# Later planned start times for the routing steps of all but the last batch row

## The chip, the cores and the metric

One Trainium2 chip, one of its cores. The metric is device time in microseconds (us) of one execution, as a median of runs. The engines are TensorE (PE; PEld is its weight load), VectorE (DVE), ScalarE (ACT), GpSimd (POOL) and SyncE (SP), each with a queue of its own that is worked through in the order of the program.

## The reference

A decoder of four layers on x of shape (4, 512, 128): four batch rows of 512 tokens. Each layer is an attention, a cross attention and a feed-forward part, each with a residual sum and a layer norm. The feed-forward parts of layers 1 to 3 are mixtures of experts with 8, 16 and 31 experts, of which a token takes the best 1, 2 and 3. Cut to the part that the change touches (layer 1; layers 2 and 3 take the best 2 and 3 in the same way):

```python
def _L1_ffn_ref(x, Wr, br, W1, b1, W2, b2):
...
    xt = x.reshape(-1, Hd)
    logits = xt @ Wr + br
    probs = jax.nn.softmax(logits, axis=-1)
    gate = jnp.max(probs, axis=-1)
    idx = jnp.argmax(probs, axis=-1)
    h1 = jnp.maximum(jnp.einsum('th,ehf->etf', xt, W1) + b1[:, None, :], 0.0)
    ye = jnp.einsum('etf,efh->eth', h1, W2) + b2[:, None, :]
    onehot = jax.nn.one_hot(idx, n_exp, dtype=xt.dtype)
    y = jnp.einsum('te,eth->th', onehot, ye) * gate[:, None]
    return y.reshape(B, S, Hd)
```

The layers call such parts in order; the whole ends, after layer 3's experts, with a layer norm whose result is the output.

## The kernel before, in words

The kernel runs as a sequence of stages with a barrier of all engines after each: a stage of attention jobs (`segment`) for layers 0 and 1 that ends with the routing of layer 1, the experts of layer 1 (`routed_experts`), a stage for layer 2 that ends with its routing, the experts of layer 2, the group attention of layer 3 (`group_attention`), a stage with the cross attention of layer 3 and its routing, the experts of layer 3. Stages 1, 2 and 3 below mean the three that end with a routing.

In such a stage each of the four batch rows is a chain of jobs, and the rows are interleaved. An attention job splits queries and keys into parts (POOL, some on DVE), moves them (SP queue), takes the maximum of each row of scores (`max`, PE then DVE), then exponentials (`exp`, PE then ACT), multiplies by the values (`values`, PE), copies (`o_copy`, ACT), turns (`gather`, PE) and divides (`share`, DVE), multiplies by the output weights (`out`, PE), and normalises (`post_a` on DVE, `root` on POOL, `post_b` on DVE). `back` (PE) and `back_evac` (ACT) turn the result for the next job.

The last job of a batch row is its routing (`route`, from line 252). Its steps, with their lines in the profile:

- `logits` (PE, L1702 and L1708): the tokens times the router's weights, into a PSUM bank
- `pick_a` (DVE, L2003 and L2005): maximum and shift; frees the bank
- `soft` (ACT, L1777): exponential
- `pick_b` (DVE, L1172 to L1202): softmax and best experts
- `ranks` (PE, L1209 to L1213): for each token, how many before it took the same expert, into a PSUM bank
- `slots` (DVE, L1229 to L1279): each token's place in the sorted list; frees the bank after its first five instructions
- `pages` (DVE, L1286 to L1317): bookkeeping for the next row, and the gates
- `stage` (POOL, L1138 and L1139) and `label` (POOL, L1147): build the rows that are sent
- `scatter` (POOL, L1155): 4, 8 or 12 indirect DMAs a row (stages 1, 2, 3) that send the tokens to their places; those of the last row go at the beginning of the experts' stage

What waits for what stands in `needs` (from line 384). Within a row each step needs the one before. Across rows, `pick_a` needs `pages` of the row routed before, and `pick_b` its `label`; `stage` waits for earlier scatters where its buffer is used again. `self.routes` lists the routing jobs in the order of the rows, and the last one is `self.routes[-1]`.

The order of the instructions on each engine is laid down when the program is built, by `Plan.count` (from line 655): a model of the engines that goes forward in time. For each engine, `first_of` (line 695) goes through the waiting items and takes the one that can begin earliest; between items less than 0.12 us apart, the one with the earlier rough due time. `ready` (line 681) says when an item can begin: the end of the last thing that it needs, plus a small hop. The item's end is its start plus a length from `length` or `passes`; it goes into `ended`, from which later items take their start. Only the order leaves this model: on the chip the engines wait for semaphores, never for a time.

Two things in the model matter here besides the order. Two PSUM banks (`psA` and `psB`) are shared by all small products: `values`, `gather`, `turn`, `out`, `back`, `rows`, `q`, `k`, `v`, `logits`, `ranks`. An item that opens a bank begins when one is free, and the item that closes it frees it. And where the model sees PE idle, it lays fillers in front of the next item: matmuls of constants, each counted as 0.22 us at full clock, as many as fit into the gap:

```python
if begin < window + W:
    length = 0.22 / clock
    if at - begin < (0.8 if fills == 0 else 0.3) + length or not closed or not self.order["PE"]:
        break
    fills, begin, active = fills + 1, begin + length, active + length
```

On the chip a filler is a matmul of 512 columns at L1597 (the task `fill`, line 1593). A block of them waits until the bank that it writes is free, and then runs whole.

Of the kernel before, what the change touches and what calls it, by code (L numbers as in the profile page):

```python
# [149 lines left out]


OPENS = ("q", "k", "v", "rq", "rk", "rows", "gather", "turn", "out", "back", "hidden", "logits", "ranks")


def pair_and_half(c, g, j):
# [29 lines left out]
class Plan:  # L185
# [347 lines left out]
    def opens(self, item):  # L533

        task, x = item[0:2]
        if task == "values":
            return item[2] == 0 and (item[3] == 0 or not x.job.att.split_values)
        return task in OPENS or (task == "local" and x.att.local)

# [115 lines left out]
    def count(self):  # L655
# [22 lines left out]
        def hop(a, b):  # L678
            return 0.0 if a == "ISSUED" else 0.06 if a == b else 0.26 if a == "PE" else 0.1

        def ready(engine, item):

            if (engine, item) not in begin_at:
                if any(a not in ended for a in after[engine, item]):
                    return None
                begin_at[engine, item] = max([ended[a] + hop(a[0], engine) for a in after[engine, item]], default=0.0)
            at = begin_at[engine, item]
            if item[0] == "root" and self.roots.get((item[1], item[2])) != rooted:
                return None
            if engine == "PE" and self.opens(item):  # L690
                unused = [f for f in bank_free if f is not None]
                at = max(at, min(unused)) if unused else None
            return at

        def first_of(engine):

            found = None
            for i, item in enumerate(waiting[engine]):
                at = ready(engine, item)
                if at is None:  # L700
                    continue
                at = max(at, free[engine])
                if found is None or at < found[0] - 0.12:
                    found = (at, i)
                if found[0] <= free[engine]:
                    break
            return found

        while any(waiting.values()):
# [3 lines left out]
            item = waiting[engine].pop(i)  # L713
# [2182 lines left out]
```

How the kernel before makes its waits and increments, by code:

```python
def since(eng, sem, n):  # L78
    if n > 0:
        eng.wait_ge(sem, n)
# [827 lines left out]
            @block.sync  # L909
# [2 lines left out]
                sp.dma_start(mask_f, io["masks"]).then_inc(loads, 16)  # L912
                sp.dma_start(mask_q_i, io["mask_q"]).then_inc(loads, 16)
                sp.dma_start(mask_k_i, io["mask_k"]).then_inc(loads, 16)
                sp.dma_start(w_q8_i, io["w_q8"]).then_inc(loads, 16)
                sp.dma_start(e_b2[:], io["e_b2"]).then_inc(loads, 16)
                sp.dma_start(ctxT[:], io["ctxT"]).then_inc(loads, 16)
                sp.dma_start(pack[:, 0:FIRST_W], io["pack"][:, 0:FIRST_W]).then_inc(loads, 16)
                for b in range(B):
                    sp.dma_start(xt[:, b], io["x"].rearrange("b (t p) d -> p b t d", p=P)[:, b]).then_inc(loads, 16)
                sp.wait_ge(cast, 3)
                for hb in range(2):
                    for k in range(K_SLOTS):
                        sp.dma_start(k_stack[64 * hb + R_BIAS:64 * hb + R_MAX, k],
                                     zeros_bf[:].unsqueeze(1).to_broadcast([3, H // 2, S])).then_inc(zeroed, 16)
                    for k in range(C_SLOTS):
                        sp.dma_start(kc_stack[64 * hb + R_BIAS:64 * hb + R_MAX, k],
                                     zeros_bf[:, 0:SC].unsqueeze(1).to_broadcast([3, H // 2, SC])).then_inc(zeroed, 16)
                sp.wait_ge(zeroed, 16 * 2 * (K_SLOTS + C_SLOTS))
                sp.wait_ge(loads, 16 * 12)
```

## Time and profile before

| what | us |
|---|---|
| three runs | 2500.33, 2488.06, 2477.15 |
| median | 2488.06 |
| the profiled execution, its own time | 2486.54 |
| its span, from the first to the last instruction | 2484.6 |
| PE busy in it | 2100.0 (85%) |
| DVE busy | 1537.5 (62%) |
| ACT busy | 1161.9 (47%) |
| POOL busy | 607.7 (24%) |

The mean granted clock of PE over the span is 0.892 of full speed. All rows of the profile come from the one profiled execution; its time is the span and 1.9 us around it. A time like 2302.05 counts from the start of the span. In the rows, L1597 is a line of the kernel; what stands before the arrow is written, what stands behind it is read; x49 is the number of instructions merged into the row. An idle time in brackets is that of the engine ahead of the row, with the instruction that ended it.

### The profile page before, as it was taken

The page shows a single profiled execution, that of the slowest core. Times are in us where ns is not written, and L with a number is a line of the kernel's source. Part 1 is how long each engine was busy: PE and PEld are TensorE (multiplying, and loading weights), DVE is VectorE, ACT ScalarE, POOL GpSimd, SP SyncE. Part 2 cuts the span into 40 slices and gives each one's busy share as a digit, 9 for nine tenths or more (in the row PEclk, how much of TensorE's full clock was granted, in tenths as well). Part 3 has the DMA queues.
Part 4 walks back from the last instruction along what each step waited for, and adds up shares of the span by engine and source line. Part 5 has one row for each costly group of instructions (what it writes and reads, how often), then busy time and mean ns, then how long its engine had stood idle before and what let it go on. Part 6 is the DMA issues. An engine that isn't in the chain of part 4 may idle for free. (4 is left out here: it accounts for less than half of the span.)

```text
span 2484.6 us, 44836 instructions
## 1 busy us (share of the span) xinstructions
PE 2100.0 (85%) x15577; PEld 1056.6 (43%) x15608; DVE 1537.5 (62%) x3533; ACT 1161.9 (47%) x2248; POOL 607.7 (24%) x951
## 2 busy tenths in 40 slices
PE   4799999997799999886999999888596998788482
PEld 1133355443323334473555444443494344334362
DVE  5678766657888855546566655545366776447445
ACT  1377765572167765231465566662143443151141
POOL 4102102113421102243121111214241000215563
PEclk8799999898889999986898989888797999898696
DMA  4500111110101100071111000100492000100374
GB/s 147 191 27 27 28 40 31 29 30 1 49 16 30 41 18 17 14 250 54 37 32 34 23 22 12 34 22 27 161 342 78 1 1 1 45 17 27 87 196 146
DMA packets 135676, 148.34 MB, mean 60 GB/s; under 512 B 30033, under 2 KB 120593, under 8 KB 134174
## 3 DMA queue, kind: packets, MB, share of 16 engines
q1 hardware_dynamic: 97374, 100.77, 13.7%
q10 hardware_dynamic: 30272, 28.60, 3.6%
q0 software_dynamic: 7808, 16.10, 1.8%
q8 instruction: 127, 2.08, 0.4%
q14 instruction: 95, 0.78, 0.1%
HBM read 72.42 MB, written 26.99 MB: 40 GB/s over the span
## 5 line engine op out<-in xcount | busy, mean ns | idle before, releaser
L1896 DVE TENSOR_REDUCE maxima<-psM 128x2 f32<-128x1024 f32 (+4 forms) x640 | 678.1, 1081 | 349.0 <-PE psM L1544 131.1
L1755 ACT ACTIVATE probs<-psE 128x512 f32<-128x512 f32 (+2 forms) x1248 | 699.6, 584 | 408.1 <-PE psE L1567 190.9
L1567 PE MATMUL psE<-q_stack,k_stack 53*128 53x512 bf16 (+3 forms) x1152 | 372.1, 360 | 44.5 <-ACT probs L1755 35.1
L1544 PE MATMUL psM<-k_stack,q_stack 51*128 51x512 bf16 (+3 forms) x1280 | 353.4, 351 | 9.2 <-DVE maxima L1896 5.9
L1567 PEld LDWEIGHTS psE<-q_stack,k_stack 53*128 53x128 bf16 x1152 | 98.0, 94 | 242.1 <-ACT probs L1755 155.3
L2464 POOL DMA_INDIRECT by_token<-probs,y_slot x148 | 141.7, 958 | 130.2 <-DVE probs L2408 113.8
L1544 PEld LDWEIGHTS psM<-k_stack,q_stack 51*128 51x128 bf16 x1280 | 102.7, 98 | 165.4 <-issue 89.4
L1474 PE MATMUL psM<-masks_bf,ident_bf 64*128 64x128 bf16 (+2 forms) x832 | 156.1, 270 | 5.2 <-DMA k_stack<-k_parts 5.1
L1474 PE MATMUL psE<-masks_bf,ident_bf 64*128 64x128 bf16 (+2 forms) x960 | 156.2, 248 | 0.0
L2082 POOL TENSOR_SCALAR pool_t<-mean_var 128x4 f32<-128x4 f32 x60 | 14.9, 248 | 576.4 <-DVE mean_var L1820 572.5
L1587 PE MATMUL psB<-probs,values 128*32 128x256 f32 (+3 forms) x1728 | 154.3, 429 | 1.4 <-ACT probs L1755 0.9
L1587 PE MATMUL psA<-probs,values 128*32 128x256 f32 (+3 forms) x1600 | 149.1, 445 | 2.8 <-ACT probs L1755 1.7
L2352 ACT COPY probs<-psE 128x128 f32<-128x128 f32 x148 | 39.2, 265 | 172.3 <-PE psE L2286 169.4
L1060 POOL CAST k_parts<-work 128x512 bf16<-128x512 f32 (+2 forms) x29 | 12.5, 433 | 404.1 <-issue 238.7
L1567 PE MATMUL psE<-q_stack,kc_stack 53*77 53x512 bf16 x256 | 98.0, 437 | 13.2 <-ACT probs L1755 12.1
L1474 PEld LDWEIGHTS psE<-masks_bf,ident_bf 64*128 64x128 bf16 x960 | 93.9, 98 | 28.4 <-issue 3.8
L2286 PE MATMUL psE<-pack,probs 128*128 128x128 f32 x148 | 45.2, 306 | 71.8 <-DMA probs<-sorted 71.6
L1060 POOL CAST q_parts<-work 128x512 bf16<-128x512 f32 x36 | 22.1, 613 | 340.6 <-DVE work L1850 201.5
L1597 PE MATMUL psB<-masks_bf,ident_bf 128*128 128x512 bf16 x356 | 91.5, 412 | 15.2 <-DVE ot L1929 8.1
L1597 PE MATMUL psA<-masks_bf,ident_bf 128*128 128x512 bf16 x329 | 85.2, 412 | 12.3 <-DVE yt L1963 4.2
L1474 PEld LDWEIGHTS psM<-masks_bf,ident_bf 64*128 64x128 bf16 x832 | 81.2, 101 | 28.4 <-issue 14.9
L2404 DVE TENSOR_SCALAR y_slot<-probs,pack 128x1 int32<-128x1 int32 x148 | 31.7, 214 | 87.0 <-PE psA L2311 47.7
(508 smaller groups left out, 3736.4 us busy)
## 6 DMA issues: line engine op xcount, KB each, us to landing
q_stack<-q_parts SPq DMA_DIRECT2D x432, 64.0 KB
values<-experts_dram SPq DMA_DIRECT2D x40, 514.0 KB, 4.9
q_stack<-experts_dram SPq DMA_DIRECT2D x79, 128.5 KB, 3.2
k_stack<-k_parts SPq DMA_DIRECT2D x156, 64.0 KB
probs<-sorted ACTq DMA_DIRECT2D x148, 65.0 KB, 4.6
hid<-experts_dram SPq DMA_DIRECT2D x15, 514.0 KB, 4.8
work<-experts_dram SPq DMA_DIRECT2D x15, 514.0 KB, 4.8
sorted<-hid ACTq DMA_DIRECT2D x7, 1024.0 KB, 10.7
```

Of the source, the lines that this page charges most:

```text
L1060: me.mark(engine.tensor_copy(out[:, 0, 0:n], src[:, 0:n]))
L1474: last = nc.tensor.matmul(view, ident_bf[lo:lo + 64, side, 0:view.shape[0]], both[lo:lo + 64, side, at:at + wide].unsqueeze(1) .to_broadca ...
L1544: out, len(heads), keys, lo, max_mask(c, t), lambda i, to, start, stop: nc.tensor.matmul(to, q_stack[lo:lo + R_MAX, job.a % Q_SLOTS, pair_ ...
L1567: lambda h, to, start, stop: nc.tensor.matmul(to, ks[lo:lo + R_END, pairs[h], k * P:k * P + c.kn], q_stack[lo:lo + R_END, job.a % Q_SLOTS, ...
L1587: last = nc.tensor.matmul(x_bank[b][32 * j:32 * j + 32, q0:q1], vs[:, k, 2 * pair + hb, :], probs[:, (e.key0 + k) % 2, j, q0:q1], start=k ...
L1597: nc.tensor.matmul(x_bank[b][:, :], ident_bf[:, 0, :], masks_bf[:, 0, 0:S], start=True, stop=True)
L1755: nc.scalar.activation(probs[0:c.kn, m % 2, heads[0]:heads[-1] + 1, q0:S], psE[0:c.kn, n % 2, 0:len(heads) * (S - q0)].rearrange("p (h q) ...
L1896: nc.vector.tensor_reduce(top, psM[:, at:at + len(banks), 0:per * keys].rearrange("p b (h k) -> p b h k", h=per), AX_X, ALU.max, negate=Tr ...
L2286: nc.tensor.transpose(psE[:, i % 2, 0:P], x_in[:, i % X_SLOTS, 0:D], ident).then_inc(t_full, 1)
L2352: nc.scalar.copy(x_turned[:, i % 2], psE[:, i % 2, 0:P]).then_inc(t_taken, 1)
L2404: me.mark(nc.vector.tensor_scalar(y_slot[:, i % Y_SLOTS, :], x_in[:, i % X_SLOTS, D + 1:D + 2].bitcast(I32), col("ids", i % (B * QT), i % ...
L2464: nc.gpsimd.indirect_dma_start(by_token, bass.IndirectOffsetOnAxis(ap=y_slot[:, i % Y_SLOTS, :], axis=0), y_out[:, i % Y_SLOTS], None).the ...
```

## The change

Nine steps of a routing job, if it is not the last one of its stage, are counted by the model as ready 3.0 us later than what they need: `logits`, `pick_a`, `soft`, `pick_b`, `ranks`, `slots`, `pages`, `label` and `scatter`. `stage` is not among them, nor is any step of an attention. No instruction of a step changes, and no wait on the chip.

```diff
--- before.py
+++ after.py
@@ -150,6 +150,8 @@
 
 
 OPENS = ("q", "k", "v", "rq", "rk", "rows", "gather", "turn", "out", "back", "hidden", "logits", "ranks")
+LATER = ("logits", "pick_a", "soft", "pick_b", "ranks", "slots", "pages", "label", "scatter")
+SLACK = 3.0
 
 
 def pair_and_half(c, g, j):
@@ -687,6 +689,8 @@
             at = begin_at[engine, item]
             if item[0] == "root" and self.roots.get((item[1], item[2])) != rooted:
                 return None
+            if item[0] in LATER and item[1] is not self.routes[-1]:
+                at += SLACK
             if engine == "PE" and self.opens(item):
                 unused = [f for f in bank_free if f is not None]
                 at = max(at, min(unused)) if unused else None
```

## Rows read from the trace of the kernel before

**Rows 1.** The page: span, then busy us (share) xinstructions of each engine

```profile
span 2484.6 us, 44836 instructions
PE 2100.0 (85%) x15577; PEld 1056.6 (43%) x15608; DVE 1537.5 (62%) x3533; ACT 1161.9 (47%) x2248; POOL 607.7 (24%) x951
```

**Rows 2.** L1597 by stretch: length, busy us of PE and PEld, PEclk, DMA, GB/s

```profile
982.00:1056.00 74.00, 23.93 (x104) 10.37 (x110) 0.98 0.04 12
1665.00:1765.00 100.00, 31.66 (x124) 13.37 (x130) 0.82 0.08 25
2224.00:2320.00 96.00, 37.58 (x157) 16.22 (x162) 0.82 0.08 26
```

**Rows 3.** Timeline of DVE: start, us, engine, line, operation; idle before, releaser

```profile
982.69 0.19 DVE L2003 TENSOR_REDUCE routing<-psB 128x4 f32<-128x32 f32 x1
1046.20 0.19 DVE L2003 TENSOR_REDUCE routing<-psA 128x4 f32<-128x32 f32 x1 [3.27 <-PE psA L1708]
1055.09 0.19 DVE L1313 TENSOR_TENSOR gates<-picks_f,routing 128x32 f32<-128x32 f32 x1
1666.14 0.22 DVE L2003 TENSOR_REDUCE routing<-psB 128x4 f32<-128x64 f32 x1
1752.87 0.23 DVE L2003 TENSOR_REDUCE routing<-psB 128x4 f32<-128x64 f32 x1 [2.68 <-PE psB L1708]
1764.67 0.29 DVE L1317 TENSOR_REDUCE gates<-rprobs 128x64 f32<-128x128 f32 x1
2225.03 0.29 DVE L2003 TENSOR_REDUCE k_stack<-psA 128x4 f32<-128x124 f32 x1
2245.45 0.58 DVE L1317 TENSOR_REDUCE gates<-k_stack 128x124 f32<-128x372 f32 x1
2302.05 0.29 DVE L2003 TENSOR_REDUCE k_stack<-psA 128x4 f32<-128x124 f32 x1
2319.14 0.58 DVE L1317 TENSOR_REDUCE gates<-k_stack 128x124 f32<-128x372 f32 x1
```

**Rows 4.** Timeline of PE and DVE at the end of stage 3

```profile
2276.90 13.35 PE L1597 MATMUL psB<-masks_bf,ident_bf 128*128 128x512 bf16 x49 [2.10 <-DVE yt L1963]
2290.09 0.26 PE L1209 MATMUL psB<-k_stack,earlier_bf 128*128 128x31 bf16 x4
2290.54 0.33 DVE L1229 TENSOR_SCALAR k_stack<-k_stack 128x31 f32<-128x31 f32 x1 [3.09 <-PE psB L1213]
2293.63 12.68 PE L1597 MATMUL psB<-masks_bf,ident_bf 128*128 128x512 bf16 x57
```

**Rows 5.** Timeline of PE and DVE: fillers before max, stages 1, 2

```profile
1002.17 5.13 PE L1597 MATMUL psB<-masks_bf,ident_bf 128*128 128x512 bf16 x23 [0.72 <-DVE yt L1963]
1007.87 0.80 DVE L1896 TENSOR_REDUCE maxima<-psM 128x8 f32<-128x616 f32 x1 [3.27 <-PE psM L1536]
1699.49 9.67 PE L1597 MATMUL psA<-masks_bf,ident_bf 128*128 128x512 bf16 x43
1709.46 2.21 DVE L1896 TENSOR_REDUCE maxima<-psM 128x8 f32<-128x616 f32 x3 [7.55 <-PE psM L1536]
```

**Rows 6.** Timeline of ACT and PE: the first row's turned copy, its logits

```profile
972.06 0.59 ACT L1806 COPY xT<-psA 128x512 f32<-128x512 f32 x1 [0.40 <-PE psA L1022]
981.23 0.18 PE L1702 MATMUL psB<-rows,ones 3*128 3x32 bf16 x1
1663.81 0.59 ACT L1806 COPY xT<-psB 128x512 f32<-128x512 f32 x1
1664.63 0.20 PE L1702 MATMUL psB<-rows,ones 3*128 3x64 bf16 x1
2216.47 0.58 ACT L1806 COPY xT<-psB 128x512 f32<-128x512 f32 x1
2223.41 0.22 PE L1702 MATMUL psA<-rows,ones 3*128 3x124 bf16 x1
```

**Rows 7.** Timeline of POOL: one scatter of many, stage 3

```profile
2302.70 0.96 POOL L1155 DMA_INDIRECT sorted<-values,slot_i  x1 [0.30 <-issue]
```

## The prediction

> **What bounds the kernel now.** The page comes first: one span of 2484.6 us, TensorE (PE) busy for 85% of it [rows 1]. That share says little here, because part of it is filler: matmuls of constants at L1597 that the planner lays into every gap it foresees on PE. So the next view is busy time by stretch, for L1597 alone, over the three stretches in which rows are routed (982 to 1056, 1665 to 1765, 2224 to 2320 us): fillers take 23.9, 31.7 and 37.6 us of 74, 100 and 96 us [rows 2]. Everything outside these three stretches (some 2,215 us) is planned before the first routing step of its stage can be ready, or belongs to other stages, so its order can't change.
>
> Third, the timeline of VectorE (DVE) gives each stretch its frame [rows 3]: the first row's `pick_a` (L2003), the last row's `pick_a`, and the last instruction of the last row's `pages` (L1313 or L1317), with which the stage ends on DVE. First to last `pick_a` takes 1046.20 - 982.69 = 63.5 us, 1752.87 - 1666.14 = 86.7 us and 2302.05 - 2225.03 = 77.0 us. The last row's chain, with nothing left beside it, takes C = 9.1, 12.1 and 17.7 us (1046.20 to 1055.09 + 0.19, 1752.87 to 1764.67 + 0.29, 2302.05 to 2319.14 + 0.58). Four such chains must run one after another, since `pick_a` of a row needs `pages` of the row before: three take 27.3, 36.3 and 53.1 us of the 63.5, 86.7 and 77.0. The rest is attention work of later rows between them. So before, the last row's attention and the chains share the bound in stages 1 and 2, and the chains come closest to it in stage 3.
>
> Fourth, what a filler does to real time. In stage 3, PE ran 49 fillers for 13.35 us ahead of the third row's `ranks`, which began at 2290.09, and DVE waited 3.09 us for it [rows 4]. In stage 1, 23 fillers (5.13 us) held a `max` step and DVE stood still for 3.27 us; in stage 2, 43 of them (9.67 us) cost it 7.55 us [rows 5]. A gap in the plan thus becomes time on the chip: whatever the planner believes to be idle, PE spends.
>
> **The change, part by part.** No instruction is added to a routing step and none is taken away; only the planner's start times move. For every row but the last, each of nine steps starts in the plan at the earliest 3.0 us after its inputs are there. A step's end is counted from its start, and the next step waits for that end, so the slack adds up along the chain. Between `pick_a` of one row and `pick_a` of the next lie six delayed starts: `soft`, `pick_b`, `ranks`, `slots`, `pages`, and the next `pick_a`. The planned distance of two rows grows to C + 18; from the last but one row to the last it is C + 15, as the last row has no slack; the first `pick_a` itself starts 3 us later. The last `pick_a` then lies 3C + 18 + 18 + 15 + 3 = 3C + 54 us behind the place where the first one is now.
>
> In stage 1 that is 27.3 + 54 = 81.3 against 63.5, so +17.8; in stage 2, 36.3 + 54 = 90.3 against 86.7, so +3.6; in stage 3, 53.1 + 54 = 107.1 against 77.0, so +30.1. Together +51.5 us.
>
> `logits` of the first row: in stages 1 and 3 its input was copied 8.6 and 6.4 us before it ran (972.06 + 0.59 to 981.23; 2216.47 + 0.58 to 2223.41), so 3 us more hide behind what PE did meanwhile. In stage 2 it ran 0.2 us after the copy (1663.81 + 0.59 to 1664.63), and 3 us are to be paid [rows 6]. That makes +54.5.
>
> Waits for a busy engine or bank come on top. `logits` of the second and third row are now planned long before their `pick_a` and hold one of the two PSUM banks until then; `ranks` and the last row's attention share the other. The nearest row: in stage 3 the first row's chain, among attention work, took 2245.45 + 0.58 - 2225.03 = 21.0 us instead of 17.7, 3.3 more [rows 3]. I take 3.3 once per stage, +9.9. The bounds are 0 (the slack leaves the others room) and 3.3 for each of nine rows, +29.7. The sum is +64.4 us.
>
> Does this planned time become real? While the chain waits out its slack in the plan, PE has nothing else once the attention is done, and the planner fills it. It counts 0.22 us a filler; 57 of them took 12.68 us, 0.222 each [rows 4]. PE comes to `ranks` when the plan says, however early DVE had the picks. I therefore take the delay in full. The bound below: while attention still runs, PE's gaps are its own, and the first row's 15 us in stages 1 and 3 need not be carried over; 54.5 - 30 = +24.5.
>
> [Rows 4] show `ranks` behind its 49 fillers. The Trainium skill, "TensorE: Matmul & The Clock Gate", section "Architectural detail", states that MATMULs stay in program order and only weight loads are pulled ahead; the trace agrees, and by that rule nothing shortens the queue. The same page, "Back-to-back issue gap", gives about 131 ns for each 512-column matmul of a stream. By that figure the fillers would take only 0.6 of the planned gap, and I estimate about half of the sum, some +35 us. The trace differs, with 222 ns.
>
> What else moves. On the Pool queue (POOL) the scatters of rows 0 to 2 move with `slots`, 1.26 us each (0.96 + 0.30 of issue) [rows 7]; the largest set, 12 in stage 3, takes 15.1 us, and lies beside the last row's 17.7 us on DVE. `stage` of a later row waits for them in stages 1 and 2; 8 scatters of 10.1 us stand there beside 12.1 us. Without that cover up to 10 us a stage would show. The POOL reciprocal roots and the SP queue's moves of the last attention go ahead of the delayed steps, not behind them. The last row's attention gets DVE earlier, which removes the 3.27 and 7.55 us [rows 5], but it no longer ends last: `pick_a` of the last row waits for `pages` of the row before, so this gain is worth nothing. What is late next is the last row's whole chain, then the barrier of the stage.
>
> The profiled execution took 2486.5 us for a span of 2484.6, and the median of the three runs is 2488.06, 1.5 above it. 2486.5 + 64.4 = 2551 us.
>
> **The rivals.** First, the plan's waits are not executed, only the order. If fillers don't hold PE, each stage has one chain more behind its last attention step (9.1 + 12.1 + 17.7 = +38.9) and loses the three stalls behind fillers (3.27 + 7.55 + 3.09 = 13.9). Where the moved chain was itself in the attention's way, its cost cancels. So between -13.9 and +25.0; in the middle +5.6, 2492 us. For it: in stage 1 fillers are only a third of the stretch [rows 2]. Against it: three stalls behind fillers, and 0.222 us each. The page's 131 ns above is a weaker form of this rival.
>
> Second, faster: the chains get out of the way of the last row's attention, and none is left behind it. DVE now takes routing steps of rows 0 to 2 ahead of `max` and `share` of row 3. Were this the whole effect, one chain per stage and the stalls would go: -38.9 - 13.9 = -52.8, 2434 us. It decides if `pages` of the third row stay ahead of the last row's `post_b` in at least two stages. Against it: three planned chains of C + 18 = 27.1 us need 81 us in stage 1, where the last row is ready after 63.5 [rows 3].
>
> Third, that the change does nothing to the order is excluded: the chain's steps have other DVE work within 3 us of them in all stages.
>
> **How the numbers follow.** Forecast, slower by the plan's delay: 0.78, with its own range from 2486.5 + 24.5 = 2511 to 2486.5 + 54.5 + 29.7 = 2571. Order alone: 0.15, between 2473 and 2512. Faster: 0.07, at 2434. For 8 in 10 the range takes the forecast's whole range and the upper part of the second case, and a little above for single-bank attention: 2500 to 2575. One per cent, about what a measurement of this kernel can tell from no change, is 24.9 us, so 2463 and 2513. Almost all of the forecast lies above (0.76); order alone and the forecast's edge give 0.17 within; 0.07 below.
>
> **What would show it.** In the changed profile: the last row's `pick_a` later by about 18, 7 and 30 us and a few us of waits; fillers in the three stretches up by about the same total, near 150 us from 93 [rows 2], in long blocks ahead of `ranks`; DVE idle ahead of `slots` (L1229, two lines down) put down to PE's `ranks`; the last row's `post_b` before the third row's `pick_a`; everything before 980 us unchanged. The forecast is wrong if `ranks` come right behind `pick_b` (fillers too few or too short), if the third row's `pages` still end before the last row's `post_b`, or if the planned rows are not 18 us further apart.

## The result, and the profile after

The changed kernel takes 2574.68 us (median of four runs, 2567.12 to 2580.57) against 2485.78 for the kernel before, run beside it (four runs, 2477.15 to 2500.33). The ratio is 1.0333, with a 95% interval from 1.0297 to 1.0369: slower by 88.9 us. The forecast was 2551 us, +64.4, in a range from 2500 to 2575. The direction and the main mechanism came true, and the time came out 0.3 us below the upper end of the range; two of the four runs lie above it.

The profiled execution took 2577.39 us, and its span is 91.0 us longer than that of [rows 1]. The page's span, and busy us (share) and instructions of each engine:

```profile
span 2575.6 us, 45618 instructions
PE 2189.7 (85%) x15965; PEld 1091.9 (42%) x16004; DVE 1536.1 (60%) x3533; ACT 1161.5 (45%) x2248; POOL 606.6 (24%) x951
```

DVE, ACT and POOL run the same instructions for the same time as in [rows 1]. PE has 388 matmuls and 89.7 us more. These are fillers (line 1601 now, since every line from `count` on stands four lower). Their busy time in the three routing stretches, with columns as in [rows 2]:

```profile
984.00:1098.00 114.00, 49.98 (x204) 21.09 (x212) 0.86 0.03 8
1719.00:1820.00 101.00, 46.32 (x195) 19.91 (x202) 0.92 0.07 22
2284.00:2416.00 132.00, 87.23 (x374) 38.27 (x384) 0.94 0.06 19
```

That is 183.5 us, where [rows 2] have 93.2. The frame of the stages on DVE, answering to [rows 3] (`pick_a` is L2007 now, the end of `pages` L1317 or L1321, the first instruction of `slots` L1233):

```profile
984.73 0.19 DVE L2007 TENSOR_REDUCE routing<-psB 128x4 f32<-128x32 f32 x1
1081.05 0.19 DVE L2007 TENSOR_REDUCE routing<-psA 128x4 f32<-128x32 f32 x1
1091.81 0.17 DVE L1233 TENSOR_SCALAR routing<-routing 128x8 f32<-128x8 f32 x1 [7.93 <-PE psB L1217]
1719.52 0.23 DVE L2007 TENSOR_REDUCE routing<-psB 128x4 f32<-128x64 f32 x1
1800.10 0.23 DVE L2007 TENSOR_REDUCE routing<-psB 128x4 f32<-128x64 f32 x1
1812.40 0.17 DVE L1233 TENSOR_SCALAR routing<-routing 128x16 f32<-128x16 f32 x1 [7.55 <-PE psA L1217]
2284.80 0.29 DVE L2007 TENSOR_REDUCE k_stack<-psA 128x4 f32<-128x124 f32 x1
2382.60 0.18 DVE L1233 TENSOR_SCALAR k_stack<-k_stack 128x31 f32<-128x31 f32 x1 [18.92 <-PE psA L1217]
2391.72 0.29 DVE L2007 TENSOR_REDUCE k_stack<-psB 128x4 f32<-128x124 f32 x1
2407.17 0.18 DVE L1233 TENSOR_SCALAR k_stack<-k_stack 128x31 f32<-128x31 f32 x1 [7.41 <-PE psA L1217]
2415.17 0.58 DVE L1321 TENSOR_REDUCE gates<-k_stack 128x124 f32<-128x372 f32 x1
```

First to last `pick_a` now takes 96.3, 80.6 and 106.9 us (before 63.5, 86.7 and 77.0). In each stage, in the last row too, DVE stands still ahead of `slots` and waits for PE's `ranks`. What PE does meanwhile stands in its timeline, here of stage 3, third and last row:

```profile
2357.76 24.55 PE L1601 MATMUL psA<-masks_bf,ident_bf 128*128 128x512 bf16 x111
2382.15 0.26 PE L1213 MATMUL psA<-k_stack,earlier_bf 128*128 128x31 bf16 x4
2383.62 23.27 PE L1601 MATMUL psA<-masks_bf,ident_bf 128*128 128x512 bf16 x105 [1.06 <-DVEq L1242]
2406.73 0.26 PE L1213 MATMUL psA<-k_stack,earlier_bf 128*128 128x31 bf16 x4
```

This is the picture of [rows 4] at twice the size: 111 fillers in place of 49, and 18.92 us of standing still in place of 3.09. `ranks` itself takes a quarter of a microsecond.

### The profile page after: what moved, and what is told of

Same layout as the page of the kernel before. It is cut to its first block and busy times, and to the rows that moved or that the text cites. A ratio compares the mean times of both kernels' runs of the same rounds, so it can differ in the third digit from the quotient of the medians.

```text
span 2575.6 us, 45618 instructions
## 1 busy us (share of the span) xinstructions
PE 2189.7 (85%) x15965; PEld 1091.9 (42%) x16004; DVE 1536.1 (60%) x3533; ACT 1161.5 (45%) x2248; POOL 606.6 (24%) x951
## 5 line engine op out<-in xcount | busy, mean ns | idle before, releaser
L1601 PE MATMUL psA<-masks_bf,ident_bf 128*128 128x512 bf16 x604 | 150.8, 407 | 21.4 <-DVE yt L1967 5.1
L1601 PE MATMUL psB<-masks_bf,ident_bf 128*128 128x512 bf16 x469 | 118.9, 410 | 21.3 <-DVE ot L1933 10.7
L1571 PE MATMUL psE<-q_stack,kc_stack 53*77 53x512 bf16 x256 | 98.3, 435 | 11.5 <-ACT probs L1759 11.2
L1601 PEld LDWEIGHTS psA<-masks_bf,ident_bf 128*128 128x128 bf16 x625 | 62.5, 104 | 103.3 <-issue 19.9
```

The lines of the kernel that those rows point to most:

```text
L1571: lambda h, to, start, stop: nc.tensor.matmul(to, ks[lo:lo + R_END, pairs[h], k * P:k * P + c.kn], q_stack[lo:lo + R_END, job.a % Q_SLOTS, ...
L1601: nc.tensor.matmul(x_bank[b][:, :], ident_bf[:, 0, :], masks_bf[:, 0, 0:S], start=True, stop=True)
```

## The experiments

All times below are medians (single runs where the changed kernel is profiled again), set against the kernel before on the same chip (2489.79 us for the first four kernels, 2490.19 for the next four). In "last chain" the end of the last row's `pages` is counted from its `pick_a`.

**Is it the order or the fillers?** Both kernels without any filler once the first row's `logits` have run; the order of all other instructions stays:

```diff
-                    rest = rest_needed
+                    rest, begun = rest_needed, False
...
-                        task, job = item[0:2]
+                        task, job, begun = item[0], item[1], begun or item[0] == "logits"
...
-                        elif task == "fill":
+                        elif task == "fill" and not begun:
```

Of the changed kernel, expected: 

> The changed order, but the fillers (matmuls of constants) are left out from the first logits of each of the three stages on; nothing that the result needs is left out. Theory one (the plan's waits reach the chip through the fillers): the DVE idles ahead of slots that end with PE's ranks, 6.0 + 3.4 + 7.9, 3.0 + 7.6 and 4.8 + 18.9 + 7.4 = 59 us in the changed kernel, go, and a part of the 9.2, 9.6, 6.5 and 10.6 us blocks that stand ahead of the last row's attention steps too; a lower granted clock gives a little back: 2480 to 2520 us. Theory two (the order itself costs: chains behind the attention, banks held by logits): 2550 to 2580, as with the fillers.

Of the kernel before, expected: 

> The order of before, with the fillers left out from the first logits of each of the three stages on, as the control of the run beside it. Theory one: the three stalls behind fillers (3.3, 7.6 and 3.1 us) go, PE is slower for lack of clock: 2470 to 2490 us, so that the order alone, the run beside it less this one, is worth -10 to +40 us. Theory two: the same as before, 2486, and the run beside it lies 65 us or more above this one.

Measured: 2515.3 us (ratio 1.0099, 1.0064 to 1.0135) and 2488.8 us (0.9996, 0.9963 to 1.0029). The fillers of the kernel before cost nothing that can be measured. Those of the changed kernel cost 63 us (88.9 - 25.5), and the order alone costs 25.5. The first theory put most of the loss on the fillers, and that holds; but a quarter is left without any. Both figures contain what the fillers do for the clock: without them the granted clock was at 0.50 for most of the time from 20 us behind the first `pick_a` of each stage, in both kernels. One place where the order costs time can be seen in stage 1 of the changed kernel without fillers, in DVE's timeline at the second row's `pick_b` (L1176):

```profile
1028.99 0.26 DVE L1926 RECIPROCAL recip<-psA 128x16 f32<-128x16 f32 x1 [12.79 <-PE psA L1026]
1029.29 0.29 DVE L1933 TENSOR_TENSOR ot<-psA,recip 128x128 f32<-128x128 f32 x1
1029.50 0.18 DVE L1176 TENSOR_REDUCE routing<-logits 128x4 f32<-128x32 f32 x1
```

`share` of the last row (L1926, L1933) now stands ahead of `pick_b`, because the plan held `pick_b` back by 3 us. DVE waits 12.79 us for the attention's product and has nothing else, while `pick_b` is not let past. Before, the same row's `pick_b` had its place ahead of that `share`. With the fillers the same wait is the longest of DVE in stage 1:

```profile
1029.12 0.26 DVE L1926 RECIPROCAL recip<-psA 128x16 f32<-128x16 f32 x1 [19.30 <-PE psA L1026]
```

The whole 25.5 us can't be traced this way. In the one profile of this kernel the three stages, from first `pick_a` to the end of the last `pages`, are together only 9 us longer than before (+18.1, -10.6 and +1.4); the other 18 us lie outside, where the four profiles of the changed kernel alone differ by 13 us. So the plan's slack becomes time in two ways: fillers ahead of a step, and an attention step that really waits ahead of it.

**Does the slack add up along the chain?** Two other slacks of the same plan. First, all of it on two of the nine steps:

```diff
-LATER = ("logits", "pick_a", "soft", "pick_b", "ranks", "slots", "pages", "label", "scatter")
-SLACK = 3.0
+LATER = ("soft", "pick_b")
+SLACK = 9.0
```

> Only soft and pick_b are counted as later, but by 9.0 us each, which makes the same 18 us between two rows and the same 54 us up to the last pick_a. Theory one (the sum of the slack along the chain counts, not the step that carries it): within 15 us of the changed kernel, 2560 to 2590, less what the last chain owes to slots and pages (they carry no slack here, so the 7.9, 7.6 and 7.4 us ahead of the last slots shrink to 1 to 2): 2545 to 2575. Theory two (what counts are the two PSUM banks, which pick_a, ranks and slots now hold longer): faster, 2486 to 2530.

Measured: 2558.6 us, ratio 1.0258 (1.0223 to 1.0293), +68.8, with last chains of 11.8, 14.0 and 18.1 us. Two steps of 9 us cost nearly what nine of 3 us cost, so for the whole it is the sum along the chain that counts. Of the 20 us between them the last chains give back 16. Stage by stage the two are not alike: first to last `pick_a` takes 83.3, 98.4 and 111.3 us here, and 96.3, 80.6 and 106.9 in the changed kernel.

Second, a third of the slack on all nine:

```diff
-SLACK = 3.0
+SLACK = 1.0
```

> The change with a slack of 1.0 us instead of 3.0, on the same nine steps. Theory 1 (the slack adds up along the chain and costs time only where 3C + 18 s exceeds the distance that the first and last pick_a had before): with s = 1.0 the planned distances are 27.3 + 18 = 45.3, 36.3 + 18 = 54.3 and 53.1 + 18 = 71.1 us against 63.5, 86.7 and 77.0 before, so no stage is longer by the chain; only the hold ahead of the last row's ranks is left, a third of 7 us in each stage, about +7. Between 2488 and 2505. Rival (any slack that puts the routing steps behind the attention costs the +25 us that the order alone cost without fillers): 2510 to 2520, with the last row's attention ending earlier than before and a whole chain behind it in each stage.

Measured: 2518.9 us, ratio 1.0111 (1.0051 to 1.0172), +28.7. Here my formula fell: it gave no chain delay at all. DVE's frame of stage 3, first and last `pick_a`:

```profile
2247.33 0.29 DVE L2007 TENSOR_REDUCE k_stack<-psA 128x4 f32<-128x124 f32 x1
2334.33 0.29 DVE L2007 TENSOR_REDUCE k_stack<-psA 128x4 f32<-128x124 f32 x1
```

They are 87.0 us apart, where 3C + 18 is 71.1 and the kernel before has 77.0. Stage 1 has 75.0 (formula 45.3, before 63.5). The loss does not begin where the chain becomes longer than the attention beside it; it is there at 1 us of slack already: 10.0 to 11.5 us in stages 1 and 3, against 29.9 to 32.8 for 3 us (stage 2 became shorter both times). The last chains were nearly those of before (9.1, 12.1, 18.8), so the hold that I expected there was not there either. The time lies in the rival's 2510 to 2520; whether order or fillers make it was not tested at this slack.

**Which fillers?** Three parts of them left out of the changed kernel, each by one condition on the task that follows in PE's order (`then`). First the block ahead of the last row's `ranks`:

```diff
-                    for item in plan.order["PE"]:
+                    for item, then in zip(plan.order["PE"], plan.order["PE"][1:] + [("end", None)]):
...
-                        elif task == "fill":
+                        elif task == "fill" and then[0:2] != ("ranks", plan.routes[-1]):
```

> The changed kernel without the one block of fillers that stands ahead of the last row's ranks in each stage (71, 80 and 105 of them). Theory one: the last slots then wait only for their own picks, so 7.9 + 7.6 + 7.4 less 3 times 0.5 = 21 us go: 2553 us, within 8. Theory two (the fillers lie beside work of DVE): no change, 2575.

Measured: 2565.5 us, ratio 1.0274 (1.0227 to 1.0322), 13 us less than the changed kernel, counted from the kernel before beside each. That lies between the two theories, 4.5 us above the range of the first. The last chains fall to 9.5, 12.6 and 18.0 us, as expected, and the stall is gone, here in stage 1:

```profile
1093.46 0.17 DVE L1233 TENSOR_SCALAR routing<-routing 128x8 f32<-128x8 f32 x1 [0.53 <-PE psB L1217]
```

That is 19.7 us off the three last chains. Part of it came back within the same profile: in stage 3 first to last `pick_a` took 112.3 us instead of 106.9, with granted clocks down to 0.81 and 0.84 where the changed kernel had 1.00. Why the clock was lower there stays open.

Then those ahead of all `logits` and `ranks`, and, the other way round, only these kept:

```diff
-                        elif task == "fill":
+                        elif task == "fill" and then[0] not in ("logits", "ranks"):
```

```diff
-                        elif task == "fill":
+                        elif task == "fill" and (not begun or then[0] in ("logits", "ranks")):
```

> The changed kernel without the fillers ahead of logits and ranks, in all rows; those ahead of attention steps stay. Theory 1 (the blocks ahead of ranks carry the delay): the last chains fall back to 9, 12 and 18 us (-21 us), stage 3 loses most of its excess of 30, and 2515 to 2540 us are left. Rival (every filler costs alike, so the delay is carried by the 371 that stay nearly as well): 2545 to 2570.

> The changed kernel without the fillers that stand ahead of attention steps once the first row's logits have run; the fillers ahead of logits and ranks stay (427 of 798 in the plan). Theory 1 (the blocks ahead of ranks carry the plan's delay, those ahead of the attention of stage 1 cost some 14 us on top, because they hold rows and gather behind DVE's work): stages 2 and 3 and the last chains as in the changed kernel, stage 1 about 14 us shorter, some 2560 us (2545 to 2570). Rival (the 14 us of stage 1 are the lower clock after PE had been idle, and fillers are what keeps it up): no gain or a loss, 2572 to 2595, with a granted clock at or below 0.5 in more of stage 1.

Measured: 2533.5 us without them (ratio 1.0198, 1.0150 to 1.0245) and 2562.7 us with them alone (1.0283, 1.0227 to 1.0339). Counted against the kernel before, the 427 ahead of `logits` and `ranks` cost 45.5 us (88.9 - 43.4) and the 371 ahead of attention steps 16.4 us (88.9 - 72.5). Together they make 62 of the 63 us above: within the intervals of some 12 us the parts add up, and the routing steps' own fillers carry nearly three quarters. Both times lie in the ranges of the first theory. With the blocks ahead of `logits` and `ranks` alone, stage 1 took 84.9 us from first to last `pick_a` instead of 96.3, although the granted clock was at 0.50 for longer, from 1015 to 1065 us. That is what the first theory said of the blocks ahead of `rows` and `gather` (14 us expected, 11 measured). But in the kernel that keeps these blocks and lacks those ahead of `logits` and `ranks`, where the clock did not fall to 0.50, stage 1 took 83.0 us. So as far as these profiles show, the blocks cost those 11 us only together with the lower clock. Stages 2 and 3 were to stay as they were, and took 75.3 and 99.1 us instead of 80.6 and 106.9.

**Is the low clock of stage 1 the change's doing?** In stage 1 the granted clock fell to 0.50 in the changed kernel, and in the kernel without fillers ahead of `logits` and `ranks` it did not. Up to the second row's `slots` both run the same instructions in stage 1. Four stretches of the one and three of the other, from the block ahead of `rows` on (busy us of PE, PEld, DVE, ACT, POOL, then PEclk, DMA, GB/s):

```profile
1003.50:1013.50 10.00, 9.51 (x38) 3.89 (x37) 5.30 (x30) 0.39 (x1) 4.11 (x4) 0.83 0.09 28
1013.50:1023.50 10.00, 8.87 (x36) 3.94 (x37) 0.00 (x0) 3.73 (x7) 0.00 (x0) 0.89 0.01 3
1023.50:1033.50 10.00, 10.00 (x30) 2.39 (x29) 2.14 (x11) 3.99 (x8) 0.19 (x1) 0.50 0.00 0
1033.50:1043.50 10.00, 9.57 (x32) 2.75 (x31) 0.91 (x5) 4.40 (x8) 0.00 (x0) 0.50 0.00 0
```

```profile
1008.80:1018.80 10.00, 9.74 (x39) 4.00 (x39) 5.42 (x30) 0.17 (x1) 4.11 (x4) 0.83 0.09 28
1018.80:1028.80 10.00, 8.70 (x41) 3.99 (x45) 0.00 (x0) 4.20 (x8) 0.00 (x0) 1.00 0.01 3
1028.80:1038.80 10.00, 9.94 (x51) 3.21 (x43) 2.69 (x13) 7.07 (x14) 0.19 (x1) 1.00 0.00 0
```

From the first of the fillers ahead of `rows` to the second row's `ranks` the changed kernel took 1042.70 - 1003.56 = 39.1 us, the other 1039.39 - 1008.86 = 30.5: 8.6 us apart, with nothing but the clock different in these rows. To see whether this is chance, the changed kernel was profiled three times more, with the same expectation (the second and third of these repeat it):

> The changed kernel itself, profiled again. In its first profile and in the run without fillers ahead of the last ranks, the second row's chain of stage 1 ran at a granted clock of 0.50; in the run without fillers ahead of logits and ranks the same instructions up to there ran at 1.00. Theory 1 (the clock there falls in some executions and not in others of the same program): of three profiles at least one keeps 1.00 between 20 and 60 us behind the first pick_a, and its stage 1 takes 85 to 90 us from first to last pick_a; the others 93 to 97. Rival (the changed program always falls to 0.50 there, and the other run differed by what it left out): all three near 0.50 and 93 to 97 us.

> As for the second look at the changed kernel: by theory 1 stage 1 takes 85 to 90 us where the granted clock stays at 1.00 and 93 to 97 where it falls to 0.50; by the rival it falls in every profile.

> As for the second and third look at the changed kernel: by theory 1 stage 1 takes 85 to 90 us where the granted clock stays at 1.00 and 93 to 97 where it falls to 0.50; by the rival it falls in every profile.

Measured: 2565.4, 2576.2 and 2573.1 us; first to last `pick_a` of stage 1 took 96.4, 93.7 and 96.3 us, and the clock was at 0.50 for a full 10 us stretch in each. The first half of the rival holds for this kernel: all four profiles fall. Its second half, that the other kernel differs by what it left out, is not shown: that kernel was profiled once, and it runs the same instructions up to that point. What kept it at full clock stays open. The profiles of the other five kernels with slack fell to 0.50 in stage 1 too. The kernel before stayed at 1.00 there, and fell to 0.50 when its fillers were left out, so the low clock does not belong to the change alone. The four also show where a run's time varies: stage 2 took 80.6 to 80.8 us, stage 3 106.9 to 109.0, but the stretch ahead of stage 1 984.6 to 992.7 and that between stages 1 and 2 608.9 to 622.0.

**Can the kernel before be made faster by the same lesson?** The plan of before lays its fillers twice ahead of a narrow `max` step, whose first half issues nothing. Without the first of the two:

```diff
-                        elif task == "fill":
+                        elif task == "fill" and (then[0] != "max" or then[1].job.att.wide or then[3] == 1):
```

> The kernel before without the fillers that stand ahead of the first half of a narrow max step, which issues nothing there, so that in the queue two blocks of fillers stand behind each other (12 and 12, 35 and 35 in the plan after the first logits of stages 1 and 2, and 28 more ahead of them). Theory 1 (fillers ahead of a step that DVE waits for become time): the stalls of 3.27 and 7.55 us behind 23 and 43 fillers about halve, 3 to 6 us less, 2478 to 2486. Rival (only blocks ahead of a routing chain that ends last cost anything): no difference, 2486 to 2492.

Measured: 2491.7 us, ratio 1.0007 (0.9983 to 1.0031): no difference, as the rival said. The stall of stage 2 fell from 7.55 to 4.57 us, that of stage 1 rose from 3.27 to 4.33. DVE's `max` (L1896) and PE's block ahead of it there:

```profile
1006.51 4.17 PE L1597 MATMUL psB<-masks_bf,ident_bf 128*128 128x512 bf16 x12 [2.50 <-DVE maxima L1896]
1011.49 0.80 DVE L1896 TENSOR_REDUCE maxima<-psM 128x8 f32<-128x616 f32 x1 [4.33 <-PE psM L1536]
```

In [rows 5] the 23 fillers began right behind PE's earlier work. With the first dozen gone PE waited 2.50 us for DVE, the granted clock of that stretch was 0.83 instead of 1.00, and the dozen that stayed took 4.17 us, 0.35 each. So the first half of the block had been free, and the half that stayed ahead of `max` got slower. No version was found that beats the kernel before.

## Why the prediction was right, and where its terms were off

The sum of the prediction against the two profiles (span +91.0; that profile is 2.7 us above the median):

| term | forecast | measured |
|---|---|---|
| stage 1, first to last `pick_a`, with 3.3 of waits | +21.1 | +32.8 |
| stage 2, the same | +6.9 | -6.1 |
| stage 3, the same | +33.4 | +29.9 |
| the three last chains | 0 | +7.4 +7.0 +6.4 = +20.8 |
| the stretches before, between and behind | +3.0 | +13.6 |
| sum | +64.4 | +91.0 |

That the time lies within the range is in part luck. The three stage terms come near their sum (+61.4 forecast, +56.6 measured) only because stages 1 and 2 missed in opposite ways, by +11.7 and -13.0. The top of the range was put 4 us above the forecast's own 2571 for another reason than the last chains, which then took up that room.

- **Mechanism.** Right in its main part: planned waits become real through the fillers. 63 of the 89 us vanish with them, and slack given to two steps costs in all nearly what slack spread over nine costs. Of the signs that were named, `ranks` behind long blocks and DVE idle ahead of `slots` put down to PE are there, and the third row's `pages` end behind the last row's `post_b` in all stages. Others came only in part. The fillers take 183.5 us (forecast "near 150"). The last row's `pick_a` is later by about the forecast amount in stage 3 alone. The last row's `post_b` begins before the third row's `pick_a` in stage 3 only; in stage 1 it begins 9 us behind it (1068.06 and 1058.93), in stage 2 11 us behind it (1788.61 and 1777.88).
- **Fillers of the kernel before.** The prediction read the stalls of 3.27, 7.55 and 3.09 us as time that fillers cost the kernel. Left out altogether, they gave nothing back (2488.8 against 2489.8 us): first to last `pick_a` became 8.0 and 3.9 us shorter in stages 2 and 3 of the one profile, and 10.3 us longer in stage 1, where the clock fell to 0.50.
- **The last chains, the missed term: +20.8.** I counted no slack for the last row's steps and left its chain at C. But the planner measures PE's gap from the end of the `ranks` before, and in between lie the delayed `slots` and `pages` of the third row. PE fills all of that, and the block runs on past the last row's `pick_b`: 105 fillers in stage 3, with 7.41 us of DVE standing still. Without these blocks the last chains were back at 9.5, 12.6 and 18.0 us.
- **Stage 1, mis-sized: +32.8 instead of 21.1.** Two figures each cover most of the 11.7 us: the granted clock at 0.50 (8.6 us) and the fillers ahead of attention steps (11.4 us, 96.3 against 84.9). They can't be added; either of the two kernels that lacks one of them is back at 83 to 85 us, and the forecast was 84.6. [Rows 2] showed 0.98 for the fillers' stretch before, and I had no term for the clock nor for these blocks.
- **Stage 2, mis-sized the other way: 13 us shorter.** The clock again moves in the right direction to explain it: in the second half of the stage (50 to 80 us behind the first `pick_a`) it was 0.62, 0.67 and 0.51 before, and 1.00 in the changed kernel. The three stretches of 10 us in the kernel before, and the last three ahead of the last `pick_a` in the changed one:

```profile
1716.14:1726.14 10.00, 8.00 (x32) 2.53 (x32) 6.58 (x36) 6.25 (x13) 0.32 (x2) 0.62 0.00 0
1726.14:1736.14 10.00, 8.44 (x36) 2.24 (x40) 4.65 (x21) 4.39 (x8) 6.00 (x7) 0.67 0.10 33
1736.14:1746.14 10.00, 7.72 (x30) 4.05 (x24) 2.15 (x8) 1.17 (x2) 1.78 (x2) 0.51 0.07 22
```

```profile
1769.52:1779.52 10.00, 7.72 (x45) 3.72 (x46) 4.88 (x23) 1.05 (x2) 5.75 (x6) 1.00 0.11 35
1779.52:1789.52 10.00, 9.18 (x47) 4.81 (x47) 6.20 (x28) 0.74 (x2) 6.22 (x15) 1.00 0.06 20
1789.52:1799.52 10.00, 9.36 (x57) 5.17 (x57) 5.88 (x34) 0.58 (x1) 0.93 (x1) 1.00 0.01 2
```

  That the clock makes the whole 13 us was not tested, and there is a rival on record. The stall of 7.55 us ahead of `max` [rows 5] shrank to 2.71 us in the changed kernel; the prediction saw it going and counted it as worth nothing. The longest wait of `max` there:

```profile
1734.29 0.80 DVE L1900 TENSOR_REDUCE maxima<-psM 128x8 f32<-128x616 f32 x1 [2.71 <-PE psM L1540]
```

  Without any fillers stage 2 took 78.7 us in the order of before and 75.6 in the changed one, with the clock at 0.50 for most of it. So the higher clock is not needed for a short stage 2.
- **Stage 3: right in size, the formula not.** 3C + 54 gave +30.1 and the waits 3.3 more, the profile shows +29.9. But the slack of 1.0 shows that the formula's threshold does not exist: it gave -5.9 there, and +10.0 was measured. The two agree at 3 us by luck: the formula absorbs 24 us of 54 there and all of 18 at 1 us, whereas on the chip 24 of 54 and 8 of 18 did not appear, the same share both times.
- **"Order alone" was a rival and is also a part.** I had priced it between -13.9 and +25.0 and taken +5.6. By itself it costs 25.5, the upper bound. In stage 1 a step of the chain stands behind an attention step that waits for PE; where the rest lies stays open. The price of one more chain in each stage was wrong for stage 3, where the third row's `slots` (2290.54) already stood behind the last row's `post_b` (2286.25) in the kernel before. The faster rival failed on the point named for it, in all three stages.
- **The stretches outside, +13.6.** The first row's 3 us of `logits` were forecast. In the three further profiles of the changed kernel these stretches are 1.4, 14.8 and 7.1 us longer than in the profile of before, so most of the 13.6 can be the difference from run to run.
- **Weight of the 131 ns.** By the 131 ns that the Trainium skill, "TensorE: Matmul & The Clock Gate", section "Back-to-back issue gap", gives for a matmul of this size in a stream, half of the sum was to vanish. In the rows above 111 fillers took 24.55 us, 0.221 each at a granted clock of 1.00, so the trace's own duration was the right one. The other rule that the prediction takes from this page of the Trainium skill, that matmuls stay in program order, stands in its section "Step-by-step: what each phase is for"; [rows 4] agree with it, with `ranks` behind 49 fillers.

## What to carry to other kernels

When an order comes out of a plan, the plan's own length is the first thing to compute again with the edit: laid down anew, the three plans end 25.9, 13.6 and 38.5 us later (+78.0, measured +88.9), with the slack on two steps +74.2 (measured +68.8), with a slack of 1.0 +25.3 (measured +28.7). The sums agree better than the stages, which came out 40.2, 0.9 and 36.3 us longer in the profile of the changed kernel. A delay that a plan only believes in becomes real wherever something is laid into it: fillers ahead of a step, or another step that waits in the same queue. Follow the gap to the step behind the delayed ones too, since its filler block starts where the delayed step was planned.

## What the runs showed of the hardware that was not expected

- What fillers cost depends on what stands behind them: those of the kernel before cost nothing that can be measured (2488.8 us without, 2489.8 with), while one block of 24.55 us in the changed kernel left DVE idle for 18.92 us. Where they stand the granted clock is also higher: without them it was at 0.50 for most of the routing stretches. In its first profile the changed kernel ran at 0.99 to 1.00 from 30 us behind the first `pick_a` of stages 2 and 3 on.
- In stage 1 the granted clock went to 0.50, the lower level of 1.2 GHz, behind a stretch in which PE was busy for only 5.55 of 10 us (994 to 1004, ahead of the 34 fillers before `rows`). It was granted 0.83 to 0.89 over the next 20 us, then 0.50 for some 20 us, although PE was busy for 9.1 to 10.0 of 10 us then:

```profile
994.00:1004.00 10.00, 5.55 (x59) 3.60 (x62) 7.53 (x27) 0.58 (x1) 2.10 (x6) 1.00 0.00 1
1034.00:1044.00 10.00, 9.07 (x31) 2.65 (x32) 1.23 (x7) 4.14 (x7) 0.00 (x0) 0.50 0.00 0
```

- Such a stretch alone does not decide it: the same instructions ran at 1.00 in one profile of another kernel, and fell to 0.50 in four profiles of the changed kernel; two of these are compared above, 8.6 us apart.
